# Router fold spread over the chunks of the first units

## What was changed

On TensorE, the four fold pieces of the shared part and the first batch (`fold_router(0, .)` and `fold_router(1, .)`) go behind chunks 1, 2, 3 and 4 of unit 1, one each. The bias's products stay behind chunk 6, now with a wait for the first batch's sum. The second batch's two pieces go from behind chunk 7 of unit 1 into unit 0's second stage, behind its chunks 1 and 3. On VectorE, the copy that spreads the bias (`cbT`) goes from unit 0 to behind the first batch's sum in unit 1, the copies to `zbias` become one, and the second batch's sum and low part go into unit 1's chunks 4 and 5. On ScalarE, the high parts go before GELU of chunk 6 and behind the high part of chunk 5. The wait for the second batch's columns goes into the loop over units, in front of the second stage.

```diff
             def cond_body(v, q, last=False, route=True):
                 def between(c):
+                    if c == LAG:
+                        pe.wait_ge(fold_ready, 2)
                     if route and c == 5:
                         route_places(v - 2)
...
                 for c in range(C):
                     stage1(1, c, fc1T, 1)
-                    if 4 <= c < 6:
-                        fold_router(0, c - 4)
+                    if 1 <= c < 5:
+                        fold_router((c - 1) // 2, (c - 1) % 2)
                     if c == 6:
-                        fold_router(1, 0)
-                        fold_router(1, 1)
+                        pe.wait_ge(fold_step, 2)
                         fold_bias()
-                    if c == 7:
-                        pe.wait_ge(fold_step, 3)
-                        fold_router(2, 0)
-                        fold_router(2, 1)
                 pe.wait_ge(set_lo, SETUP)
                 pe.wait_ge(fold_ready, 1)
                 for c in range(C):
                     stage2(0, c, fc2_of(0), DL)
+                    if c == 1:
+                        pe.wait_ge(fold_step, 3)
+                    if c in (1, 3):
+                        fold_router(2, c // 2)
...
             pe.wait_ge(set_lo, FC1_PARTS + 6)
-            pe.wait_ge(fold_ready, 2)
...
                 for c in range(C):
                     between(c)
+                    if lag == C and c == 6:
+                        logit_hi(0)
                     gelu(v, c, func, bias(c), n_rows, hps[:, c % 2, :])
                     if c >= lag:
                         hi_h(v, c - lag, n_rows)
-                if lag == C:
-                    for b in range(B):
-                        logit_hi(b)
                 for c in range(C - lag, C):
                     hi_h(v, c, n_rows)
+                    if lag == C and c == 5:
+                        logit_hi(1)
...
             def fold_sum(b):
-                dve.wait_ge(fold_mm, 5 + 2 * b)
+                dve.wait_ge(fold_mm, 4 + 3 * b)
...
-                nc.vector.tensor_copy(zbias[:, b, :], ZB[:, b * E:(b + 1) * E]).then_inc(fold_step, 1)
...
             def fold_lo(b):
                 dve.wait_ge(fold_hi, b + 1)
-                dve.wait_ge(fold_step, 3 * b + 3)
+                dve.wait_ge(fold_step, 3 * b + 2)
...
-                        if c == 7:
-                            dve.wait_ge(cbcol_landed, 16 * B)
-                            dve.wait_ge(cbcol_landed2, 16 * 2 * B)
-                            nc.vector.tensor_copy(cbT[:, :, :, :], cbcol[:, :, :].unsqueeze(3).broadcast_to([P, B, KD, P])
-                                                  ).then_inc(bias_ready, 1)
                     if isinstance(v, int) and v == 1 and c == 0:
                         for n in range(2, 6):
                             setup_lo(fc2_part, n)
                             if n == 4:
                                 lo_x_cond(2, 0)
-                        for b in range(B):
-                            fold_sum(b)
-                            fold_lo(b)
+                        fold_sum(0)
+                        dve.wait_ge(cbcol_landed, 16 * B)
+                        dve.wait_ge(cbcol_landed2, 16 * 2 * B)
+                        nc.vector.tensor_copy(cbT[:, :, :, :], cbcol[:, :, :].unsqueeze(3).broadcast_to([P, B, KD, P])
+                                              ).then_inc(bias_ready, 1)
+                        fold_lo(0)
+                        dve.wait_ge(fold_mm, 5)
+                        nc.vector.tensor_copy(zbias[:, :, :], ZB.rearrange("p (b e) -> p b e", b=B)
+                                              ).then_inc(fold_step, 1)
...
                     lo_h(v, c)
+                    if isinstance(v, int) and v == 1 and c == 4:
+                        fold_sum(1)
+                    if isinstance(v, int) and v == 1 and c == 5:
+                        fold_lo(1)
```

## The computation

```python
h = gelu(x @ fc1_w.T + fc1_b)                       # 2 x 1024 x 1024, exact GELU
cond = concat([h @ fc2_w.T + fc2_b, h @ We[b].T + be[b]], -1)   # 192 + 64 outputs
S = sigmoid(cond @ Wg)                              # 8 experts
G, I = top_k(S, 2)
y = gelu(cond @ W1[e] + b1[e]) @ W2[e] + b2[e]      # tanh GELU
out = x + sum over the two chosen e of G * y
```

## Baseline

| | us |
|---|---|
| median of 3 runs | 398.39 |
| lowest, highest | 395.62, 403.24 |
| profiled execution | 400.43 |
| its span | 398.7 |
| TensorE busy (matmul) | 360.1 |
| VectorE busy | 243.3 |
| ScalarE busy | 229.4 |
| GpSimd busy | 127.6 |

### Its profile

How to read it: one execution, slowest core, us unless ns; L and a number is a source line. 1 busy time by engine, 2 the same in 40 slices (tenths; PEclk the granted TensorE clock), 3 DMA queues, 4 the chain that set the end, 5 groups by cost and what they waited for, 6 DMA issues and landing times.

```text
span 398.7 us, 9950 instructions
## 1 busy us (share of the span) xinstructions
PE 360.1 (90%) x2907; PEld 353.0 (89%) x2908; DVE 243.3 (61%) x592; ACT 229.4 (58%) x453; POOL 127.6 (32%) x98
## 2 busy tenths in 40 slices
PE   8899999989888887799999999999899999999750
PEld 8799999989888787799999999899899999999750
DVE  3543666576866754336637885696977664886420
ACT  4933666657627039476767485656577778565200
POOL 6000044421545230032134082341663513506260
PEclk9986999999999989899999999999999999999895
DMA  7937012218442673521331846463838433243041
GB/s 249 251 137 280 26 62 75 68 45 263 162 160 78 158 186 127 189 28 42 65 67 16 262 119 184 78 171 107 215 104 262 80 67 67 27 147 41 8 52 23
DMA packets 34094, 47.34 MB, mean 119 GB/s; under 512 B 3120, under 2 KB 30032, under 8 KB 33904
## 3 DMA queue, kind: packets, MB, share of 16 engines
q1 hardware_dynamic: 24736, 35.03, 27.6%
q0 software_dynamic: 7808, 10.05, 15.1%
q10 hardware_dynamic: 1520, 1.88, 1.4%
HBM read 33.45 MB, written 15.59 MB: 123 GB/s over the span
## 4 chain that ended last, share of the span: by engine, by line
PE 73%; issue 5%; DMA 5%; SPq 4%; ACT 4%; DVE 3%; ACTq 2%; POOL 2%; POOLq 0%; DVEq 0%
PE yps L488 35%; PE hps L468 26%; PE rL L468 5%; PE xps L497 3%; DMA expert_rows<-fill 2%; ACT g L720 2%; SPq L326 2%; PE rL L515 2%; DMA xu<-expert_rows 2%; SPq L284 1%; POOL out_rows L449 1%; ACT hT L726 1%; DMA out_rows<-ysb,yidx 1%; PE hps L577 1%; PE yps L577 1%
## 5 line engine op out<-in xcount | busy, mean ns | idle before, releaser
L422 POOL DMA_INDIRECT out_rows<-ysb,yidx x39 | 82.4, 2112 | 166.4 <-DVE yidx L1117 150.4
L726 ACT ACTIVATE hT<-g 128x384 fp32r<-128x384 f32 (+1 forms) x200 | 96.1, 485 | 49.2 <-PE yps L488 46.8
L720 ACT ACTIVATE g<-hps,biasT 128x384 f32<-128x384 f32 (+1 forms) x168 | 88.8, 535 | 55.3 <-PE hps L468 46.2
L841 DVE TENSOR_TENSOR hT<-g,hT 128x384 fp32r<-128x384 f32 (+1 forms) x200 | 95.2, 507 | 35.5 <-ACT hT L726 31.7
L488 PE MATMUL yps<-w2s,hT 128*128 (+1 forms) x864 | 104.9, 282 | 0.0
L468 PE MATMUL hps<-xT,w1s 128*128 (+1 forms) x624 | 94.4, 300 | 9.8 <-issue 4.0
L488 PEld LDWEIGHTS yps<-w2s,hT 128*128 128x128 f32 x864 | 102.2, 190 | 0.0
L468 PEld LDWEIGHTS hps<-xT,w1s 128*128 128x128 f32 x624 | 86.2, 188 | 13.5 <-issue 8.6
L409 POOL DMA_INDIRECT expert_rows<-rows,idx x32 | 34.3, 1073 | 91.1 <-DVE fillpos L911 83.8
L488 PE MATMUL yps<-fc2T,hT 128*128 (+1 forms) x384 | 57.4, 294 | 3.4 <-DVE rows L869 3.4
L468 PE MATMUL hps<-xT,fc1T 128*128 128x256 f32 x384 | 55.5, 285 | 1.1 <-ACT g L720 1.1
(11 more groups left out here) (161 smaller groups left out, 236.9 us busy)
## 6 DMA issues: line engine op xcount, KB each, us to landing
raw<-in_L_ffn_W SPq DMA_DIRECT2D x16, 1024.0 KB, 5.8
xu<-expert_rows SPq DMA_DIRECT2D x17, 397.5 KB, 3.8
expert_rows<-fill SPq DMA_DIRECT2D x8, 397.5 KB, 4.6
xu<-x_t SPq DMA_DIRECT2D x4, 256.0 KB, 4.8
raw<-fc_t ACTq DMA_DIRECT2D x4, 256.0 KB, 5.3
xin<-x_t SPq DMA_DIRECT2D x4, 256.0 KB, 4.0
b2bc<-in_L_ffn_b SPq DMA_DIRECT2D x1, 1024.0 KB, 4.8
b2bc<-fc_t ACTq DMA_DIRECT2D x1, 768.0 KB, 7.3
```

The source lines that it names most:

```text
L422: pool.indirect_dma_start(out[:, :], bass.IndirectOffsetOnAxis(ap=yidx[:, j:j + 1], axis=0), ysb[:, j, :], None, compute_op=ALU.add).then_ ...
L720: nc.scalar.activation(g[:, c, 0:n_rows], bank[:, 0:n_rows], func, bias=bias).then_inc(gelu_done, 1)
L726: nc.scalar.activation(hT[:, 0, c, 0:n_rows], g[:, c, 0:n_rows], ACT.Copy).then_inc(hhi_done, 1)
L841: nc.vector.tensor_tensor(hT[:, 1, c, 0:n_rows], g[:, c, 0:n_rows], hT[:, 0, c, 0:n_rows].bitcast(F32), ALU.subtract).then_inc(hsplit_done, 1)
```

## On the chip

New time over old: 0.9871, so faster.

The changed kernel took 395.74 us (median of six executions), the kernel before 398.75 us (median of six as well, the three of the section on the time before among them). The ratio of the two times is 0.9871, with a 95% interval of 0.9831 to 0.991. The medians, which hold them all, differ by 0.75%.

| us | 391.37 | 392.0 | 393.75 | 397.73 | 400.72 | 504.83 |
|---|---|---|---|---|---|---|
| clock | 0.979 | 0.978 | 0.978 | 0.962 | 0.958 | 0.651 |

The account below looks back on a forecast made before the run. TensorE was taken to bound the kernel from 18 to 40 us. About 5.0 us won by the clock minus 0.7 us for the raw-weights wait gave about 4.3 us: predicted 394.5 us, range 391.0 to 399.5 us.

Parts of the forecast that it names:

- the held clock: Unit 1 and unit 0's second stage: spread fold pieces may keep TensorE's clock from falling; about two chances in three.
- The sign: Whole kernel: predicted faster, by about 4.3 us; faster by over 2% had 0.08, within 2% 0.89.
- about 5 us on the clock: TensorE from 26 us to unit 0's second stage's end: full clock wins 1.35, 1.5 and 2.2 us, together about 5.
- half of the 2.7 us between 26 and 28.70 us: Unit 1 on TensorE: at the full clock this time would shrink by half, winning 1.35 us.
- 1.5 us of the last fold: Last sixteen fold products: 3.21 us would become 1.68 us at the full clock.
- 2.2 us of the second stage: Unit 0's second stage: 7.96 us would become eight chunks of 0.72 us, 5.8 us.
- What was taken off for waits: Behind unit 1's chunk 1: the first piece waits for the router's raw weights, so TensorE goes on about 0.7 us later.
- The other outcome: Units 0 and 1: clock still falls, earlier and for as long; 0.7 us lost, 399.1 us; no separate chance given.
- later stages move up: After unit 0's second stage: later stages, waiting for routing and its scatters, move up with the 4.3 us won.

## Looking back

### Why the prediction held, and which of its steps did not

**The main cause.** The changed kernel gains where TensorE's granted clock stays at full speed (2.4 GHz) through unit 1 and unit 0's second stage. In the kernel before it falls to half (1.2 GHz) for 10.2 us, from 26 to 36.2 us. In a trace of the changed kernel in which it held, the stretch from unit 1's first product to the end of that stage lasted 20.32 us instead of 23.77 us, 3.45 us or 0.9% of the kernel. That it is the clock, and the narrow fold and bias products that cost it, was shown by widening them from 8 to 48 columns in the kernel before, with every product left in its place: the clock held in 11 of 12 executions, judged by its mean, and the stretch took 19.70 us, though that kernel as a whole gained only 0.4%, and in its trace the expert units ran about 2 us longer than before. With the fold pieces alone put back and VectorE's and ScalarE's new order kept, the kernel took 399.83 us, 0.7% more than the kernel before in that session, so that order isn't what gains. In the second session of the changed kernel the three executions with the held clock took 393.41 to 394.93 us against 397.89 us before, which 3.45 us explains. In the first they took 391.37 to 393.75 us, 5 us or more below 398.75 us, and what goes beyond 3.45 us there is not explained.

**How often it holds.** The forecast gave the held clock two chances in three. The three traces with a held clock have means of 0.975 and 0.977, the five with a fallen one 0.953 to 0.963. Outside the early fall all eight lose 0.020 to 0.026 of the mean, so by an estimate from them a mean of 0.974 or more is a held clock, 0.967 or less a fall of the length seen before (10.2 us) or longer, and what lies between can't be placed. By this the clock held in 6 of the 9 counted executions of the changed kernel over two sessions, at 391.37 to 394.93 us, and had fallen in 3, at 397.73 to 402.1 us; in the kernel before it held in none of 30, had fallen in 26, and four (0.968 to 0.971) can't be placed. The sign was right, and the two in three fits 6 of 9, which is too few to say more. The forecast said 394.5 us, a gain of 1.0%; measured were 395.74 us against 398.75 us, with a ratio of 0.9871 (0.9831 to 0.991), and 0.9925 (0.9866 to 0.9983) in a second session. That 394.5 us came so near is partly luck, since the measured median lies in the gap between the two groups. And the executions with the fallen clock belong to the change: with them, and with all of the kernel before, the means are 395.1 against 400.3 us in the first session (without the one of 504.83 us), but 396.0 against 397.5 us, only 0.4%, in the second.

**The sizes.** The forecast put about 5 us on the clock: half of the 2.7 us between 26 and 28.70 us, 1.5 us of the last fold and 2.2 us of the second stage. The products bear it out: in the trace at the held clock two pieces took 0.79 us each instead of 3.21 us together, and the second stage's own products 6.00 us (1.44 + 1.56 + 3.00), where 5.8 us had been said and 7.96 us measured before. What was taken off for waits was too small. The forecast had 0.7 us, for the raw weights that the first piece needs: TensorE stood still for them for 1.29 us in that trace (1.47 us in the one with the fallen clock) against 0.43 us before at that place, so 0.86 us. Then 0.62 us more came ahead of the bias's products, which the forecast had put at nothing.

**The wait that was missed.** The forecast looked at TensorE's products and the raw weights, and left out VectorE's copy that spreads the bias, which the change moves. That copy now stands behind the low parts of the weights and the first batch's sum. VectorE, whose wait of 4.3 us for the copy's own data is gone, now waits 5.03 us in nearly the same place for the conditional bias rows, until 23.46 us, so it starts the low parts no earlier, and the bias copy ends at 27.3 us, 0.62 us too late for TensorE. Started from the same product the gain is 3.45 us instead of the 4.3 us forecast, and the two waits, with 0.16 and 0.62 us more than forecast, make up nearly all of that difference.

**The other outcome was priced too low.** The forecast said: if the clock still falls, it falls earlier and for as long, and 0.7 us is lost, 399.1 us. It does fall earlier, at 21 us, but it stayed at half for 13.6 us instead of 10.2 us in the profiled execution (397.73 us), and the stretch took 25.95 us, 2.2 us more than before, where 0.7 us had been forecast. The three executions of this kind took 397.73, 400.72 and 402.1 us. With only the first four pieces spread the fall lasted 17.1 us and the stretch 27.31 us. So this change isn't safe in every execution: in the two traces of it the stretch gained 3.45 us where the clock held and lost 2.2 us where it didn't.

**The gain moves on to the end.** The forecast said that later stages move up. From the end of unit 0's second stage to the third chunk of the first expert unit TensorE took 83.84 us in the kernel before, 83.86 us in the changed one with the clock fallen, and 83.78 us with it held: nothing is given back there. After that point the traces differ by themselves, see below.

The Trainium skill, "TensorE: Matmul & The Clock Gate", in "Part 1: The HAM clock gate (the "warmup" mystery)", says that the gate's ground state is the throttled one, that activity opens it, and that the moment of the change differs between runs of one kernel. Here the same program differed by more than the moment: in one trace of the changed kernel the clock fell at 21 us, in the other it stayed at 1.00 through the whole stretch. The same page's section "HAM oscillation — how this bites in real kernels" puts the loss of the clock on waits for DMA. Here the measurement shows another way to lose it: in the trace with the held clock TensorE waited 1.29 us for a DMA and 0.62 us for VectorE and kept 1.00, while in the kernel before it was busy 4.00 of 4.00 us from 20 to 24 us and all of 24 to 26 us, and lost the clock at 26 us behind narrow products.

What stays open: what decides, from one execution to the next, whether the clock holds. The wait for the raw weights isn't needed for a fall: with the pieces one chunk later, and no such wait in the trace, two of four executions still had a low mean clock. Open is also which of the narrow products do it: with only the second batch's two pieces moved one of four executions had a mean of 0.974 or more, with only the first four pieces moved one of twelve.

### What to carry to other kernels

A busy TensorE is not one that keeps its clock: look at the granted clock behind runs of products with very few moving columns, and weigh both spreading them between wide products and widening them, which cost little in its place here, as eight products took 0.82 us with 48 columns and 0.79 us with 8, though in that kernel the expert units ran about 2 us longer for a reason that wasn't tried. Judge a change to the clock by many executions with the mean clock of each, not by one pair of traces: here the profiled pair showed the stretch 2.2 us longer where the change gains 3.45 us in its better executions. And when a producer's order is changed, follow the consumer's wait to the next DMA in line; taking one wait away from VectorE only uncovered another that ended at the same time.

### What the runs showed that was not expected

Half the change can be worse than none where the clock falls: of 12 executions with only the first four pieces spread eight had mean clocks of 0.947 to 0.957, and 26 of the 30 of the kernel before stood above 0.957.

The stretch from the third chunk of the first expert unit to the end, which no experiment touches in what it computes, lasted 275.0 us in the trace of the kernel before, 270.8 us in the changed one, 272.6 us in the changed one at the held clock, 273.8 us with the pieces put back and 276.5 us with the wide products. The other three lie at 270.1 to 271.8 us. So the six traces with VectorE's new order are the shorter ones, but the time with the pieces put back, 399.83 us, shows no gain from this, and one trace of each kernel can't tell it from chance. Part of it is the same clock, which fell once or twice more between 137 and 166 us in every trace, in or behind waits of TensorE for the expert rows or for VectorE. In the kernel before:

```profile
141.47 1.03 PE L497 MATMUL xps<-ident,xu 128*128 128x128 f32 x6 [3.76 <-DMA xu<-expert_rows]
...
162.85 1.54 PE L497 MATMUL xps<-ident,xu 128*128 128x128 f32 x6 [2.71 <-DMA xu<-expert_rows]
```

and in the changed kernel at the held clock:

```profile
136.68 0.88 PE L497 MATMUL xps<-ident,xu 128*128 128x128 f32 x6 [1.84 <-DMA xu<-expert_rows]
...
157.09 1.54 PE L497 MATMUL xps<-ident,xu 128*128 128x128 f32 x6 [2.53 <-DMA xu<-expert_rows]
```

Six products take 0.88 us at the full clock and 1.54 us at half; the kernel before lost the clock in or behind both waits, this one in the second alone. The difference in the later code, up to 6.4 us between traces, is larger than the 3.45 us that the change gains where it acts.
